# Cross-attention and mixture of experts on one core: marks by step before the search's result, registers and SiLU table read ahead, ranks loaded in eight pieces, rank 2 added on VectorE, two queues at the end

## The edit

VectorE computes the marks by step (`steps_of`) before it waits for the search; only `values_of` follows the search. SyncE reads the register of a step's block before it waits for the gather, and the registers of the due steps in steps 28, 31 and 34 of the loop. TensorE reads the register of a step's expert a step earlier, and those of steps 0 and 1 before the first transpose. ScalarE loads the SiLU table ahead of the first copy of the loop. At the start, `keys(1)` goes ahead of `energies(0)`, and the moments of batch 2 behind the first normalisation. At the end each of ranks 0 to 2 is loaded in eight pieces; rank 2 is added by VectorE, without the diagonals, the filling matmuls and the matmuls that used them; one tile of rank 1 is added inside the loop; the transposes of the weights are signalled in halves; and the loads of rank 3 and the stores of the output alternate between SyncE's and ScalarE's queues. Declarations are left out of the diff.

```diff
@@ -51,7 +51,8 @@
 ABOVE = 2 * TT * TOPK * P
-EARLY_RANKS, COUNTED, FILL = TOPK - 1, 22, 10
+EARLY_RANKS, COUNTED = TOPK - 1, 22
+READ_DUE = (28, 31, 34)
 WARM = 17
@@ -296,39 +297,48 @@
 
+                home = sp.value_load(plan[0:1, 1, j:j + 1], min_val=0, max_val=BRING - 1)
                 if j < BLOCKS:
                     sp.wait_ge(gathered[j % GATHERS], 16 * (j // GATHERS + 1))
-                home = sp.value_load(plan[0:1, 1, j:j + 1], min_val=0, max_val=BRING - 1)
                 at_least(sp, t_xt, j - RING + 1)
                 sp.dma_start(xg[:, slot, :], blocks[:, bass.ds(home, 1), :].rearrange("p a d -> p (a d)")).then_inc(fetched[slot], 16)
 
             sp.wait_ge(owners_ready, 1)
             for n in range(1, RING):
                 load_tile(n, n)
+
+            counts = {}
+
+            def read_due(r):
+
+                if r == 0:
+                    sp.wait_ge(due_ready, 1)
+                counts[r] = [sp.value_load(due[0:1, n, r:r + 1], min_val=16, max_val=16 * (TILES // RING + 1))
+                             for n in range(RING)]
 
             def tile(j, slot, par):
                 if j + WRING < E:
                     load_expert(j + WRING)
                 if j + RING < TILES:
                     load_tile(j + RING, slot)
+                if j in READ_DUE:
+                    read_due(READ_DUE.index(j))
 
             each_tile(tile)
             by_rank = results.rearrange("(t k p) d -> k p t d", t=TT, k=TOPK)
             sp.wait_ge(t_w_lo, E)
             sp.wait_ge(t_up, (TT + 1) * EARLY_RANKS)
-            sp.wait_ge(due_ready, 1)
-            counts = [[sp.value_load(due[0:1, n, r:r + 1], min_val=16, max_val=16 * (TILES // RING + 1)) for n in range(RING)]
-                      for r in range(EARLY_RANKS)]
             for r in range(EARLY_RANKS):
                 for n in range(RING):
                     sp.wait_ge(scattered[n], counts[r][n])
-                sp.dma_start(picked[r], by_rank[r]).then_inc(early_in[r], 16)
+                for t in range(TT):
+                    sp.dma_start(picked[r][:, t], by_rank[r][:, t]).then_inc(early_in[r], 16)
             for n in range(RING):
                 sp.wait_ge(scattered[n], turn_of(TILES - 1 - (TILES - 1 - n) % RING))
             sp.wait_ge(t_down, TILES)
-            for t in range(TT):
+            for t in range(0, TT, 2):
                 sp.dma_start(picked_last[:, t], results[(t * TOPK + TOPK - 1) * P:(t + 1) * TOPK * P, :]).then_inc(picked_in[t], 16)
-            for t in range(TT):
+            for t in range(0, TT, 2):
                 sp.wait_ge(y_done, t + 1)
@@ -521,6 +531,7 @@
             copy_goal()
+            act.activation(primer[:], minus_half[:], ACT.Silu)
 
@@ -531,12 +542,6 @@
                 act.activation(e_silu[:, par, :], bank[:, UP + par, 0:INTER], ACT.Silu).then_inc(t_silu, 1)
-
-            def diagonals(first):
-                act.wait_ge(t_xt, TILES)
-                act.wait_ge(weight_ready, 1)
-                for t in range(first, first + TT // 2):
-                    act.activation(diag[:, t, :], cb[:, IDENT:IDENT + P], ACT.Copy, scale=weight[:, t, 2:3]).then_inc(diag_ready, 1)
 
@@ -551,8 +556,6 @@
                 copy_h(j, par)
-                if j >= TILES - 2:
-                    diagonals((j - TILES + 2) * TT // 2)
 
@@ -560,9 +563,17 @@
             each_tile(tile)
-            act.wait_ge(dense_done, 1)
             for n in range(2):
+                act.wait_ge(dense_done, n + 1)
                 act.copy(dense_t[:, n * HALF:(n + 1) * HALF], bank[0:E, n, :]).then_inc(dense_copied, 1)
+            for n in range(RING):
+                act.wait_ge(scattered[n], turn_of(TILES - 1 - (TILES - 1 - n) % RING))
+            act.wait_ge(t_down, TILES)
+            for t in range(1, TT, 2):
+                act.dma_start(picked_last[:, t], results[(t * TOPK + TOPK - 1) * P:(t + 1) * TOPK * P, :]).then_inc(picked_in[t], 16)
+            for t in range(1, TT, 2):
+                act.wait_ge(y_done, t + 1)
+                act.dma_start(out[t * P:(t + 1) * P, :], x1[:, t, :]).then_inc(stored, 16)
 
@@ -788,6 +799,10 @@
                 link(dve.reduce_sum(of_step[:], by_step[:], AX.X))
+
+            def values_of():
+
+                number = cb[:, ROW:ROW + 1]
                 link(dve.tensor_scalar(values[:, 2:3], number, of_step[:, 2:3], float(BLOCKS - 1), ALU.subtract, ALU.min))
@@ -870,11 +885,13 @@
                     add_rank(0, range(TT)[3 * (j - TILES + 3):3 * (j - TILES + 4)])
+                if j == TILES - 1:
+                    add_rank(1, range(1))
 
             def add_rank(r, tiles):
 
                 dve.wait_ge(weight_ready, 1)
-                dve.wait_ge(early_in[r], 16)
+                dve.wait_ge(early_in[r], 16 * TT)
                 if r > 0:
@@ -905,9 +922,9 @@
             first_moments(1)
-            first_moments(2)
             row_max(0)
             first_norm(0)
+            first_moments(2)
             dve.wait_ge(warmed, 1)
@@ -961,8 +978,9 @@
             steps()
+            steps_of()
             fetch_table()
-            steps_of()
+            values_of()
             owners()
@@ -980,7 +998,7 @@
 
-            add_rank(1, range(TT))
+            add_rank(1, range(1, TT))
 
@@ -992,15 +1010,19 @@
                 dve.wait_ge(picked_in[t], 16)
-                dve.wait_ge(sums_ready, t + 1)
+                dve.wait_ge(third_added, t + 1)
                 dve.scalar_tensor_tensor(x1[:, t, :], picked[TOPK - 1][:, t, :], weight[:, t, TOPK - 1:TOPK], x1[:, t, :],
                                          ALU.mult, ALU.add).then_inc(y_done, 1)
 
             for t in range(TT):
                 add_sums(t)
-                if t > 0:
-                    finish(t - 1)
-            finish(TT - 1)
+            dve.wait_ge(early_in[2], 16 * TT)
+            dve.wait_ge(sums_ready, TT)
+            for t in range(TT):
+                dve.scalar_tensor_tensor(x1[:, t, :], picked[2][:, t, :], weight[:, t, 2:3], x1[:, t, :],
+                                         ALU.mult, ALU.add).then_inc(third_added, 1)
+            for t in range(TT):
+                finish(t)
 
@@ -1179,7 +1201,7 @@
                 pe.matmul(dst, spread[:, slot, :], btab[:, :], start=True, stop=False)
-                e = owner[j] = expert(j)
+                e = owner[j]
                 pe.wait_ge(t_x_lo, j + 1)
@@ -1220,16 +1242,18 @@
                     up_tile(j + 1, (slot + 1) % RING, 1 - par)
+                if j + 2 < TILES:
+                    owner[j + 2] = expert(j + 2)
                 turn_h(j, par)
                 if j > 0:
                     down_tile(j - 1, 1 - par)
 
             keys(0)
             queries(0)
+            keys(1)
             energies(0)
+            energies(1)
             queries(1)
-            energies(1)
-            keys(1)
             pe.wait_ge(cb_in, 16)
@@ -1284,6 +1308,8 @@
             pe.wait_ge(spread_set, 1)
+            for j in range(2):
+                owner[j] = expert(j)
             turn_x(0, 0, 0)
@@ -1301,29 +1327,20 @@
                 ins = pe.transpose(bank[0:E, t // 4, t % 4 * P:(t % 4 + 1) * P], lg_exp[:, t, :], ident)
-            ins.then_inc(dense_done, 1)
+                if t % 4 == 3:
+                    ins.then_inc(dense_done, 1)
             pe.wait_ge(t_result, TILES)
 
             def second_bias(t):
                 pe.wait_ge(dense_copied, t // 4 + 1)
-                pe.matmul(bank[:, 2 + t // 2, t % 2 * D:(t % 2 + 1) * D], weigh_t[:, t * P:(t + 1) * P],
-                          cb[0:LO, TAB + 2 * INTER:COUNT], start=t % 2 == 0, stop=False, skip_group_check=True)
-
-            def weigh(t):
-
-                pe.wait_ge(diag_ready, t + 1)
-                ins = pe.matmul(bank[:, 2 + t // 2, t % 2 * D:(t % 2 + 1) * D], diag[:, t, :], picked[2][:, t, :], start=False,
-                                stop=t % 2 == 1, skip_group_check=True)
+                ins = pe.matmul(bank[:, 2 + t // 2, t % 2 * D:(t % 2 + 1) * D], weigh_t[:, t * P:(t + 1) * P],
+                                cb[0:LO, TAB + 2 * INTER:COUNT], start=t % 2 == 0, stop=t % 2 == 1,
+                                skip_group_check=True)
                 if t % 2 == 1:
                     ins.then_inc(weighted, 2)
 
             for t in range(TT):
                 second_bias(t)
-            for n in range(FILL):
-                pe.matmul(bank[:, 6, 0:2 * P], sums[:, 1, :], cb[:, BEFORE:GRID].bitcast(BF16), start=True, stop=True)
-            pe.wait_ge(early_in[2], 16)
-            for t in range(TT):
-                weigh(t)
 
```

More of the change, by code:

```diff
@@ L206, in build @@
         before = flat_xg[:, E * E:2 * E * E].rearrange("p (e f) -> p e f", e=E)
-        diag = x.rearrange("p t d -> p (t d)")[:, 0:TT * P].rearrange("p (t q) -> p t q", t=TT)
         dense_t = spare[0:E, 0:T]
@@ L253, in build @@
             sem("ranks_ready"), sem("due_ready"), sem("sums_ready"))
-        dense_done, dense_copied, diag_ready, weighted = (
```

(6 more changed lines are left out.)

## The computation

```python
# x (4, 256, 256), ctx (4, 256, 128), 16 experts of 256 -> 176 -> 256, top 4, float32
q = ctx @ Wq.T + bq;  k = ctx @ Wk.T + bk
x = x + layernorm(x) mixed by softmax(q @ k.T)            # per batch
h = layernorm(x).reshape(1024, 256)
scores = softmax(h @ gate_w.T);  the 4 highest of 16 per token, weights = their scores
y = sum over the chosen e of weight * (silu(h @ w1[e].T + b1[e]) * (h @ w3[e].T + b3[e]) @ w2[e].T + b2[e])
z = silu(h @ sw1.T + sb1) * (h @ sw3.T + sb3) @ sw2.T + sb2   # shared experts
out = x + (y + z)
```

## The kernel as it stood

| | us |
|---|---|
| time, median of three (lowest to highest) | 205.53 (205.13 to 206.87) |
| the profiled execution, its time | 206.64 |
| its span | 204.4 |
| TensorE matmul, busy | 190.3 (93%) |
| VectorE, busy | 142.8 (70%) |
| ScalarE, busy | 84.6 (41%) |
| GpSimd, busy | 91.5 (45%) |
| mean granted clock of TensorE | 0.982 |

### Profiler output for the unedited kernel

How to read it: one execution, slowest core, us unless ns; L and a number is a source line. 1 busy time by engine, 2 the same in 40 slices (tenths; PEclk the granted TensorE clock), 3 DMA queues, 4 the chain that set the end, 5 groups by cost and what they waited for, 6 DMA issues and landing times.

```text
span 204.4 us, 4225 instructions
## 1 busy us (share of the span) xinstructions
PE 190.3 (93%) x1077; PEld 162.0 (79%) x1077; DVE 142.8 (70%) x442; ACT 84.6 (41%) x224; POOL 91.5 (45%) x103
## 2 busy tenths in 40 slices
PE   7889999999968989999999999999999999978990
PEld 5458777788946879999999999989999999956670
DVE  0699999989686598888865765785555555559165
ACT  2275665514005366666633344334334433345000
POOL 0243234000057757777667777773333344426000
PEclk9999999999999999999999999999999999999579
DMA  6990124667314899999523343443332222298264
GB/s 206 369 358 2 55 89 135 141 141 146 71 42 140 249 322 299 288 273 292 208 84 124 127 152 128 133 142 122 109 105 100 80 77 73 69 377 248 82 200 162
DMA packets 21448, 33.32 MB, mean 163 GB/s; under 512 B 3280, under 2 KB 16472, under 8 KB 21339
## 3 DMA queue, kind: packets, MB, share of 16 engines
q1 hardware_dynamic: 17347, 23.73, 37.8%
q0 software_dynamic: 3792, 8.40, 12.9%
q10 hardware_dynamic: 288, 0.93, 1.4%
HBM read 20.72 MB, written 8.26 MB: 142 GB/s over the span
## 4 chain that ended last, share of the span: by engine, by line
PE 71%; DVE 10%; DMA 8%; SPq 4%; issue 4%; ACT 1%; POOL 1%; DVEq 0%; POOLq 0%
PE bank L1189 19%; PE bank L1210 17%; PE bank L1064 7%; PE bank L1174 4%; PE bank L1199 4%; PE bank L1088 3%; PE bank L1181 3%; DMA blocks<-xr 3%; DMA spare<-results 3%; SPq L320 3%; PE bank L1309 2%; PE bank L1137 2%; PE bank L1053 2%; DVE stats L579 2%; PE bank L1028 2%
## 5 line engine op out<-in xcount | busy, mean ns | idle before, releaser
L389 POOL DMA_INDIRECT results<-spare,goal_i x47 | 48.3, 1028 | 40.2 <-DVE spare L845 34.4
L1210 PE MATMUL bank<-arena,spare 88*128 x188 | 48.3, 380 | 0.0
L382 POOL DMA_INDIRECT blocks<-rows,fetch_i x32 | 32.4, 1011 | 33.1 <-DVE fetch_i L766 23.6
L1189 PE MATMUL bank<-split,xg_hi 128*128 x188 | 45.5, 324 | 1.4 <-issue 0.7
L1189 PEld LDWEIGHTS bank<-split,xg_hi 128*128 128x128 f32 x188 | 32.8, 188 | 2.1 <-issue 2.1
L1210 PEld LDWEIGHTS bank<-arena,spare 88*128 88x128 f32 x188 | 31.9, 189 | 2.7
L533 ACT ACTIVATE spare<-bank 128x176 f32<-128x176 f32 x47 | 14.9, 317 | 37.3 <-PE bank L1189 36.6
L1189 PE MATMUL bank<-split,xg_lo 128*128 x94 | 30.3, 322 | 0.0
L836 DVE TENSOR_TENSOR spare<-bank,spare 128x176 f32<-128x176 f32 x47 | 16.0, 341 | 20.4 <-ACT spare L533 19.6
L528 ACT CAST xg_hi<-bank 128x256 fp32r<-128x256 f32 x47 | 17.5, 373 | 27.5 <-PE bank L1174 26.9
L845 DVE COPY spare<-bank 128x256 f32<-128x256 f32 x47 | 19.8, 422 | 10.4 <-PE bank L1210 10.3
(11 more groups left out here) (172 smaller groups left out, 263.6 us busy)
## 6 DMA issues: line engine op xcount, KB each, us to landing
xg<-blocks SPq DMA_DIRECT2D x46, 128.0 KB
spare<-w_in SPq DMA_DIRECT2D x16, 352.0 KB, 4.8
arena<-w_in SPq DMA_DIRECT2D x1, 2816.0 KB
split<-results SPq DMA_DIRECT2D x2, 1024.0 KB, 7.1
spare<-wpack SPq DMA_DIRECT2D x3, 385.0 KB, 7.6
blocks<-xr SPq DMA_DIRECT2D x4, 256.0 KB, 6.5
rows<-blocks SPq DMA_DIRECT2D x4, 256.0 KB, 2.3
spare<-results SPq DMA_DIRECT2D x1, 1024.0 KB, 5.9
```

The costliest lines, as they stand in the source:

```text
L382: pool.indirect_dma_start(out=blocks[:, t % BRING, :], out_offset=None, in_=rows[:, :], in_offset=bass.IndirectOffsetOnAxis(ap=fetch_i[:, ...
L389: pool.indirect_dma_start(out=results[:, :], out_offset=bass.IndirectOffsetOnAxis(ap=goal_i[:, j:j + 1], axis=0), in_=result[:, slot, :], ...
L1189: ins = pe.matmul(dst, a[:, par, half, :], split[:, bass.ds(e, 1), w, cols].rearrange("p a n -> p (a n)"), start=False, stop=half == KD - ...
L1210: ins = pe.matmul(dst, e_ht[:, par, half, :], w2[:, bass.ds(e, 1), half, :].rearrange("p a n -> p (a n)"), start=half == 0, stop=half == 1)
```

## Expected

TensorE's chain of tiles was taken to bound the loop, with three waits ending last where the change acts. Savings of 1.0 (entry), 1.5 (loop end) and 3.0 us (tail), 5.5 off 205.53, gave 200.0 us, range 198.0 to 203.0.

## On the chip

New time over old: 0.9725, so faster.

The new kernel takes 200.93 us, median of four executions (200.19 to 201.56); the kernel before took 206.2 us, median of four (205.13 to 208.78). The ratio is 0.9725, 95% interval 0.9673 to 0.9777. The profiled execution took 200.19 us with a span of 198.4 us, where before it was 206.64 and 204.4. Some executions of every kernel run over 1.5% longer than the fastest one; ratios leave these out, medians and the ranges in brackets keep them.

The account below looks back on a forecast made before the run.

Parts of the forecast that it names:

- Entry, 1.0 predicted: Loop entry: SyncE reading the block register ahead of the gather's landing saves up to 0.9 us; 1.0 us counted in all.
- the rest: Loop entry: TensorE's registers, the SiLU table and the marks leave the same stretch, while the gathers keep their pace.
- Loop's end, 1.5 predicted: Loop end: registers read at steps 28 to 34 issue rank 0 about 7 us earlier; VectorE's stall goes, 1.5 us counted.
- Tail, 3.0 predicted: After the loop: filling and diagonal matmuls leave TensorE, VectorE gets eight additions; 3.0 us of the saving.
- The end of the last addition: Tail: eight additions each of ranks 2 and 3, 3.25 us per eight, follow two sums and end at 196.7.
- the bias matmuls end at 189.4, and two sums follow: Tail: bias matmuls end 2.5 us earlier than 191.92, at 189.4; two sums (0.8 us) follow, then the additions.
- not 2.2: Kernel's end: 2.2 us of store follow the last addition, as before the change, so the span is 198.9.
- The way to a slower kernel: SyncE's queue: 24 pieces delay rank 2, sixteen VectorE additions start only at 198; 207.8 us. Slower by over 1%: 0.04.
- The 1.1 us that the prediction put between span and time: Whole kernel: the time was taken as 1.1 us more than the span, as before the change.

## Looking back

### Why the prediction was right, and where its terms were off

The prediction was 200.0 us (198.0 to 203.0), 5.5 us off a median of 205.53; measured were 200.93 us against 206.2, a ratio of 0.9725. It summed three terms: 1.0 us at the entry of the loop, 1.5 at its end and 3.0 in the tail. The profiled executions differ by 1.67, 1.68 and 2.45 us there, and 0.25 in the loop, 6.0 in all. That the sum came so close is in part luck: the entry was 0.67 us too small and the tail 0.55 too large.

**Main cause.** No engine works faster. Three waits were taken off a path that runs in fixed order: a register read by TensorE and SyncE at the entry (with the table and the marks 1.67 us), a load held up by twelve register reads at the loop's end (1.33 of the 1.68 us there), and diagonal matmuls that VectorE waited for in the tail. The first two are shown by undoing them. For the third the profiles show the stretch, 2.45 us shorter, but not how much of the time it is.

**Entry, 1.0 predicted, 1.67 measured.** This term was undersized. The prediction counted 0.9 us for SyncE's read of the block register and 0.1 us for the rest. From the search to the bias matmul of step 0 the new kernel is 0.82 us shorter (12.90 against 13.72), close to the 0.9; SyncE's first copy of a block starts at 62.37 instead of 63.05. The block register, the marks by step and the SiLU table were not undone one by one, so these 0.82 us are not split among them. The step that missed is TensorE's expert register, taken as part of the rest: it stood between the bias matmul and the first expert matmul of step 0, where the profile before shows TensorE idle, and from that bias matmul to the next one the new kernel is 0.84 us shorter (3.17 against 4.01). With the expert reads alone put back the entry took 21.48 us instead of 20.40; with the whole entry put back, 22.11, as before. The profile puts the idle time down to VectorE, but to its product for step 1; the one that step 0 needs had ended 3.7 us before, at 63.1.
```profile
66.82 0.59 PE L1189 MATMUL bank<-split,xg_hi 128*128 x2 [0.69 <-DVE xg_lo L896]
...
L1163 PEldq TENSOR_LOAD <-plan x2: 310/402/495, 65.8 to 67.4; - x2
```

Behind the entry the same read costs next to nothing: with it back in place it leaves 0.53 us of idle time in step 3 (0.42 in the kernel before), and the pace from there on stays at 2.43 us a step. In one more execution of the new kernel a wait of 0.69 us for a block's copy came instead, and its entry was 21.70 us: the gain stands on transfers that arrive just in time.

**Loop's end, 1.5 predicted, 1.68 measured.** Right in mechanism: the reads held up the load of rank 0. VectorE waited 1.6 us for rank 0 in the kernel before:

```profile
181.95 1.27 DVE L881 SCALAR_TENSOR_TENSOR x<-spare,weight,x 128x256 f32<-128x256 f32 x3 [1.60 <-DMA spare<-results]
```

The reads took 7.3 us, but only the part that reached past VectorE's own arrival was on the path. With the reads ahead as the only change of the kernel before, this wait was gone, the last step took 4.73 us instead of 6.06 and the time fell to 0.994 (0.9892 to 0.9988). The other 0.35 us of the 1.68 are a step that the prediction did not have: ScalarE no longer makes diagonals ahead of its copy of the last hidden block, and with the diagonals put back into the new kernel its last step took 4.73 us too, instead of 4.38. With the reads put back into the new kernel it took 205.28 us and VectorE waited 2.56 us. Its wait began 0.9 us earlier than in the kernel before, and the load landed no earlier: the reads ended 0.9 us sooner, but VectorE could start only 6.9 us after the first of eight issues, against 6.0 after the issue of one DMA. TensorE then waited 2.40 us, and the products behind the wait ran at a clock of 0.60 and took 3.28 us instead of 1.94, so the step became 3.9 us longer. The eight pieces help nothing: with one DMA a rank the new kernel took 201.01 us.

**Tail, 3.0 predicted, 2.45 measured.** The end of the last addition was forecast for 196.7 us and came at 195.87, but by another path. In the kernel before VectorE waited 6.27 us for the diagonal matmuls (L1315):

```profile
195.90 0.76 DVE L989 TENSOR_TENSOR x<-bank,x 128x256 f32<-128x256 f32 x2 [6.27 <-PE bank L1315]
```

That wait is gone, as forecast. The step that missed is "the bias matmuls end at 189.4, and two sums follow": they ended at 188.15, and VectorE did not wait for them at all. It is busy without a gap for 12.0 us, from the last seven additions of rank 1 on, so VectorE's own work sets the end, and the bias matmuls matter only when the granted clock is low: at 0.68 they took 5.37 us and VectorE waited 0.7 us for them. Behind the last addition 2.5 us follow, not 2.2; with all loads of rank 3 and all stores on one queue it was 3.05 us. The load of rank 3 does not bind with either one queue or two.

**What stays open.** How much of the time the move of rank 2 saves. In profiles the tail took 18.81 us before and 16.73 with the move as the only change. Over ten executions that kernel's time was the same as before, 1.0009 (0.9959 to 1.0058). With the move undone in the new kernel the tail took 17.10 us, 0.74 more, at a bias clock of 0.93. With rank 2 on TensorE some 8 us of matmuls follow one another in the tail at whatever clock is granted (0.80 and 0.50 before, 0.93 and 0.60 there). Part of the 2.45 us may therefore be a difference of clocks between two profiled executions. By clock, tails with the diagonals took 18.81 us at 0.80 and 17.10 at 0.93, those without them 17.23 at 0.66 and 16.36 at 0.88, so the gap between the two in profiles is 0.7 us where the clock stayed high and about 1.6 where it fell. Alone, the early reads gave 1.2 us of time and the move none, while the whole gives 5.3; what makes up the rest beside the entry's 1.7 was not separated. On the chip with the most executions the fastest of the kernel before took 204.55 us (of 16) and the fastest of the new one 200.67 (of 4). These 3.9 us are near what the entry and the last step give without the tail, 1.67 and 1.68.

**The way to a slower kernel** was that 24 pieces crowd SyncE and rank 2 lands late. It did not happen: the last piece is issued at 183.74, loads land in 2.8 us, and rank 2 is added at 189.45, right behind the sums. (The 1.1 us that the prediction put between span and time mix a median with another execution's span; in the profiled execution of before they are 2.2 us apart.)

### What to carry to other kernels

Ahead of a transfer that another engine is waiting for, move them into an earlier stretch where their engine has slack, as into steps 28 to 34 here; inside the full pipeline here they left the pace as it was. What a delay costs is the wait that it leaves on the path, not its own length: 7.3 us of reads cost the kernel before 1.33 us. It can be more than the wait where TensorE's clock falls behind it, as 2.56 us of waiting cost 3.9 us.

Work moved from one engine to another in a tail should be judged by both engines' own queues, and by more than one profiled execution where TensorE's granted clock is falling.

### What the runs showed of the hardware

- Twelve register reads on SyncE took 7.3 us, 0.6 us each; the `TENSOR_LOAD` in them is 262 to 507 ns, 268 in the median. On TensorE one read in front of the first expert matmul cost 1.1 us, with a load of 687 ns, and 0.84 us in the kernel before, with one of 495.
- The granted clock of the bias matmuls in the tail was between 0.66 and 0.97 in the eleven profiled executions, and the same 16 records took 5.5 to 3.7 us. The Trainium skill ("TensorE: Matmul & The Clock Gate", Part 1) gives this clock two states that one sees, 1.2 and 2.4 GHz. The trace agrees: cut finer, the bias matmuls of the new kernel ran at 1.00 up to 186.4 us and at 0.50 from 187.2 on, and only the slice in which it changed has a value between (0.95); TensorE had been busy since 183.99.
- After a wait of 2.40 us TensorE's next stretch was at 0.60 (1.00 in the kernel without the wait); after one of 1.44 us in the kernel before it was still at 1.00 up to the bias matmuls. Each is one execution.
